# A grouped convolution and a gated feed-forward layer: another order in the prologue, and half A one chunk ahead in the down phase

### What is the reference?

```python
def cond(x, c, weight, c_weight, bias):          # x: 128 x 32 x 512, c: 128 x 128
    out = lax.conv_general_dilated(x, weight, (1,), [(4, 4)], feature_group_count=4,
                                   dimension_numbers=('NCH', 'OIH', 'NCH'))   # 9 taps, 8 channels a group
    return out + einsum('nd,od->no', c, c_weight)[:, :, None] + bias[None, :, None]
def ffn(h):                                      # W_gate, W_up: 1376 x 512, W_down: 512 x 1376
    return (silu(h @ W_gate.T) * (h @ W_up.T)) @ W_down.T
y = x + ffn(cond(x, cond_128, fside_S_0))        # all float32
```

### Which lines change?

The convolution of the first group goes ahead of the first weights on GpSimd and in the queue; its transposes alternate between two banks, and are issued two steps ahead. Of the first group's staging half B's DMAs of chunks 1 to 3, and the bias loads, are issued by ScalarE's queue. The first S3 sum moves to GpSimd; the later groups' sums move from GpSimd to VectorE, all in halves of a tile. The down weights are loaded into the four tiles that held the gate and up weights, in place of two of their own; the ring has 16 slots, not 14. In groups after the first the down units are ordered with half A one chunk ahead of half B, and in all groups unit 1 is split before the last chunk's gating is done. The residual of x is loaded into the gated operand's own tiles as they come free, not into the staging and mixing tiles.

```diff
-    NS = 14
+    NS = 16
-    NDOWN = 2
+    NDOWN = NNAT
     def units(g):
-        return ([(f, 0) for f in range(FC)] + [(f, 1) for f in range(FC)] if g == 0 else
-                [(f, half) for f in range(FC) for half in range(2)])
+        if g == 0:
+            return [(f, 0) for f in range(FC)] + [(f, 1) for f in range(FC)]
+        return [(0, 0)] + [unit for f in range(FC - 1) for unit in ((f + 1, 0), (f, 1))] + [(FC - 1, 1)]
+        def down_nat(f):
+            return w_nat[:, (f + 2) % NDOWN, 0:L].rearrange("d (q f) -> d q f", q=KC)
-        def res_at(g, tt):
-            return mix[:, tt, :] if g == 0 and tt < OB else stage[:, tt // OB, tt % OB, :]
+        def res_at(tt):
+            return g_all[:, tt, 0, :]
+        def xt_bank(grp, k):
+            return chain_ps[0] if grp == 0 and k % 2 == 1 else xt_ps
+        def ahead(g, m):
+            steps = (("split", RAW_A1), ("split", RAW_A2), ("split", RAW_B2), ("sum", K_S1), ("split", K_S1), ("sum", K_S3),
+                     ("split", K_S3), ("sum", K_S2), ("split", K_S2), ("sum", K_S4), ("split", K_S4))
+            n = m - (FC if g == 0 else 3)
+            return steps[n] if g + 1 < G and 0 <= n < len(steps) else (None, None)
...
             def load_down(f):
                 if f >= NDOWN:
                     sp.wait_ge(down_turned, f - NDOWN + 1)
+                else:
+                    sp.wait_ge(permuted[f % 2], FC - 1 + f // 2)
...
+            def load_res(g, tt):
+                sp.wait_ge(g_lo_done, UNITS * g + units(g).index((tt, 0)) + 1)
+                sp.dma_start(res_at(tt), x[:, g * 2 * OB + tt, :]).then_inc(res_loaded[tt], LD)
...
             load_x(0, 1)
             load_nat(0)
             load_x(0, 2)
+            load_x(0, 3)
             load_nat(1)
-            load_x(0, 3)
             stage_chunk(0, 0)
+            stage_chunk(0, 1, range(OB))
+            stage_chunk(0, 2, range(OB))
             load_nat(2)
-            stage_chunk(0, 1)
-            save_products(0)
+            stage_chunk(0, 3, range(OB))
             sp.wait_ge(x_blocked, 2)
             load_x(1, 0)
-            stage_chunk(0, 2)
-            stage_chunk(0, 3)
+            save_products(0)
             load_nat(3)
...
+                    if g == 0 and f == FC - 2:
+                        for early in range(NDOWN):
+                            load_down(early)
-                    if g == 0 and f >= FC - NDOWN:
-                        load_down(f - FC + NDOWN)
+            def mix_h_first(q):
                 for half in range(2):
+                    pool.wait_ge(staged[half][q], LD * OB)
+                pool.tensor_tensor(s_first[K_S3][:, q, :], stage[:, 0, q, :], stage[:, 1, q, :], ALU.subtract).then_inc(s_done[K_S3], 1)
...
-            permute(0)
             block_x(0, 1)
             block_x(0, 2)
             block_x(0, 3)
-            permute(1)
+            permute(0)
             block_x(0, 4)
             block_x(0, 5)
-            mix_t(0)
             block_x(0, 6)
             block_x(0, 7)
+            permute(1)
+            mix_t(0)
+            mix_h_first(0)
             mix_t_lo(0)
+            mix_h_first(1)
...
-                if g + 1 < G:
-                    mix_h(g + 1)
...
             turn_x(0, 0)
             toep_products()
+            turn_x(0, 1)
             for k in range(STEPS):
-                if k < STEPS - 1:
-                    turn_x(0, k + 1)
-                if k == 1:
-                    turn_gate(0)
-                if k == 2:
-                    turn_up(0)
-                if k == 5:
-                    turn_gate(1)
-                if k == 6:
-                    turn_up(1)
                 if k == 0:
                     conv_head(0)
+                if k + 2 < STEPS:
+                    turn_x(0, k + 2)
+                if k == 3:
+                    turn_gate(0)
+                if k == 4:
+                    turn_up(0)
                 conv_step(0, k)
+            turn_gate(1)
+            turn_up(1)
...
+            def stage_second(i):
+                act.wait_ge(conv_out, 2 * i + 3)
+                for o in range(OB, CG):
+                    act.dma_start(stage[:, 1, i, (o - OB) * P:(o - OB + 1) * P], win_first[o:P:CG, i, :, :]).then_inc(staged[1][i], LD)
...
-                if 2 <= k <= 5:
-                    prepare(0, k - 2)
+                if 3 <= k <= 6:
+                    prepare(0, k - 3)
                 if k in (4, 6):
-                    split_h(0, RAW_A1, k // 2 - 2)
-                    split_h(0, K_S3, k // 2 - 2)
+                    stage_second(k // 2 - 1)
...
+            def mix_h(g, kind, q):
+                a1, a2, b1, b2 = (stage[:, half, i + q, :] for half in range(2) for i in (0, 2))
+                if kind == K_S1:
+                    dve.wait_ge(staged[1][q], LD * OB * (g + 1))
+                    dve.wait_ge(hc_done[RAW_B2], hc_count(g, q))
+                    dve.tensor_tensor(b2, b1, b2, ALU.add).then_inc(s_done[K_S1], 1)
...
+                    if last:
+                        split_g(g, 1)
...
-                for m in range(1, UNITS):
+                for m in range(2, UNITS):
                     split_g(g, m)
                     if g == 0 and m < FC:
                         split_down(m)
-                    if ahead.get(m) is not None:
-                        split_h(g + 1, ahead[m])
+                    step, kind = ahead(g, m)
+                    for q in range(2):
+                        if step == "split":
+                            split_h(g + 1, kind, q)
+                        elif step == "sum":
+                            mix_h(g + 1, kind, q)
```

### What did one profiled run look like?

One profiled execution on the slowest core, in us unless ns is written; L12 is line 12 of the kernel. 1 busy time (PEld: TensorE's weight loads), 2 busy tenths in 40 slices (PEclk: granted clock), 3 DMA queues, 4 the chain that ended last, 5 costly groups with the idle time before them and its releaser, 6 DMA issues.

```text
span 828.8 us, 10248 instructions
## 1 busy us (share of the span) xinstructions
PE 763.9 (92%) x3451; PEld 617.8 (75%) x3451; DVE 444.7 (54%) x664; ACT 273.2 (33%) x498; POOL 131.7 (16%) x141
## 2 busy tenths in 40 slices
PE   4658999996789999999899999999899999998998
PEld 3446888884667778888678878888678888886886
DVE  2777587774239454455582554555682444554223
ACT  2335455552234123332342223332342133223121
POOL 3423445530006010100060000100050000000000
PEclk7968999999799999999999999999999999999999
DMA  5355467653787766766635486766536486676502
GB/s 157 110 156 193 154 226 241 222 180 120 220 296 236 273 203 194 208 186 183 190 102 183 158 258 193 209 183 188 167 102 200 156 258 197 193 192 176 166 26 102
DMA packets 114259, 152.38 MB, mean 184 GB/s; under 512 B 11712, under 2 KB 49760, under 8 KB 114208
## 3 DMA queue, kind: packets, MB, share of 16 engines
q1 hardware_dynamic: 114208, 151.72, 59.2%
HBM read 108.95 MB, written 34.34 MB: 173 GB/s over the span
## 4 chain that ended last, share of the span: by engine, by line
PE 84%; DVE 8%; DMA 4%; issue 2%; SPq 2%; ACT 1%; POOL 1%; DVEq 0%; ACTq 0%; POOLq 0%
PE bank L661 49%; PE bank L693 26%; PE bank L581 3%; PE bank L576 2%; DMA down_nat<-in_L_ffn_W_down 2%; DVE g_lo L936 2%; PE bank L556 2%; DVE hc_lo L936 2%; DMA w_nat<-in_L_ffn_W_gate 1%; DVE ring L936 1%; PE bank L617 1%; DVE stage L1119 1%; PE bank L599 1%; PE bank L590 1%; SPq L330 0%
## 5 line engine op out<-in xcount | busy, mean ns | idle before, releaser
L661 PE MATMUL bank<-hc_hi,ring 128*128 128x512 f32 (+1 forms) x1232 | 388.6, 397 | 10.0 <-DVE hc_lo L936 8.0
L661 PEld LDWEIGHTS bank<-hc_hi,ring 128*128 128x128 f32 (+1 forms) x1232 | 226.3, 187 | 62.1 <-issue 7.2
L661 PE MATMUL bank<-hc_lo,ring 128*128 128x512 f32 (+1 forms) x616 | 242.6, 394 | 0.0
L693 PE MATMUL bank<-ring,g_hi 128*128 128x512 f32 (+1 forms) x704 | 223.0, 398 | 11.5 <-DVE g_lo L936 11.5
L693 PEld LDWEIGHTS bank<-ring,g_hi 128*128 128x128 f32 (+1 forms) x704 | 133.5, 192 | 41.9 <-DVE g_lo L936 14.1
L753 ACT ACTIVATE mix<-bank 128x512 f32<-128x512 f32 (+1 forms) x132 | 78.9, 597 | 222.6 <-PE bank L661 222.6
L693 PE MATMUL bank<-ring,g_lo 128*128 128x512 f32 (+1 forms) x352 | 139.0, 395 | 0.0
L661 PEld LDWEIGHTS bank<-hc_lo,ring 128*128 128x128 f32 (+1 forms) x616 | 115.1, 187 | 27.2
L936 DVE TENSOR_TENSOR g_lo<-g_all,g_hi 128x512 fp32r<-128x512 f32 (+1 forms) x88 | 75.2, 858 | 88.8 <-ACT g_hi L753 88.8
L753 ACT ACTIVATE g_hi<-g_all 128x512 fp32r<-128x512 f32 (+1 forms) x88 | 55.0, 629 | 129.3 <-PE bank L693 129.3
L1087 DVE TENSOR_TENSOR mix<-bank,mix 128x512 f32<-128x512 f32 (+1 forms) x44 | 30.4, 691 | 94.8 <-ACT mix L859 94.8
(11 more groups left out here) (102 smaller groups left out, 582.3 us busy)
## 6 DMA issues: line engine op xcount, KB each, us to landing
ring<-saved SPq DMA_DIRECT2D x319, 256.0 KB, 2.9
saved<-ring SPq DMA_DIRECT2D x99, 256.0 KB, 2.1
stage<-in_x SPq DMA_DIRECT2D x28, 256.0 KB, 5.3
out_y<-stage SPq DMA_DIRECT2D x28, 256.0 KB, 3.5
x_in<-in_x SPq DMA_DIRECT2D x13, 512.0 KB, 4.9
stage<-win SPq DMA_DIRECT2D x96, 64.0 KB, 2.1
w_nat<-in_L_ffn_W_gate SPq DMA_DIRECT2D x10, 256.0 KB, 2.9
w_nat<-in_L_ffn_W_up SPq DMA_DIRECT2D x10, 256.0 KB, 3.4
```

The source lines that it names most:

```text
L661: mm = pe.matmul(bank[0:w, :], wt, hv, start=fresh and q == 0 and t == 0, stop=q == 1 and t == 2, skip_group_check=not fresh)
L693: mm = pe.matmul(acc(half, tt)[:], gs, wd, start=f == 0 and t == 0, stop=f == FC - 1 and t == 2)
```

### How fast was the old version?

| what | value |
|---|---|
| median of 3 runs | 831.62 us (831.24 to 832.51) |
| profiled execution | 830.57 us, span 828.8 us |
| TensorE (PE) busy | 763.9 us, 92% |
| VectorE (DVE) busy | 444.7 us, 54% |
| ScalarE (ACT) busy | 273.2 us, 33% |
| GpSimd (POOL) busy | 131.7 us, 16% |
| chain that ended last | PE 84%, DVE 8%, DMA 4%, issue 2% |
| mean traffic | 184 GB/s |

### What happened to the run time?

Run time went down by 6.0%.

The changed kernel takes 781.80 us (median of four runs, 780.97 to 782.24) against 832.07 us for the kernel before (same number of runs); the ratio is 0.9398, with a 95% interval of 0.9372 to 0.9423.

What follows compares the result with a forecast made beforehand. The prediction took TensorE, busy for 764 of the 829 us span, to bound the kernel. Its terms 12 + 9.5 + 11 = 32.5 us lead from 831.6 to about 799 us, with a range of 786 to 814.

Steps and rivals of the forecast that it cites:

- Down weights: counted 12 us: First group's down phase: four buffers filled early remove 12 of TensorE's 16.0 us of waits for transposed down weights.
- the discount of 4 us for a nearly saturated DMA: First down phase: same bytes in less time raise DMA share from 0.74 to near 0.9, so only 12 of 16 us count.
- Later down phases: counted 9.5 us: Down matmuls' 11.5 us wait for the gated operand's split: half A's one-chunk lead and moved sums win 9.5 us.
- the sums' move to VectorE: Down phases: sums no longer run on GpSimd beside VectorE's splits; part of the 9.5 us, with no size of its own.
- Prologue: counted 11 us: Kernel's start: TensorE's idle time, including 7.7 us for a block of x behind a weight tile, yields 11 us.
- The low clock behind the stops: TensorE's time at a lower clock can be won; granted clock 0.67 noted from 40 to 60 us, no separate size.

### Why the time fell by more than was forecast

**The main cause of the outcome.** TensorE sets the time, and before the change it stopped for results that stood late in another engine's program or in SyncE's queue; most of the longer stops were paid again, because the matmuls behind them ran at half the clock. Between the two traces TensorE's idle time falls by 36.6 us and its busy time, for the same matmuls, by 12.5 us. Put back one at a time, the parts cost: two tiles for the first group's down weights, with a queue that waits for the last gating ahead of the third load, 20.0 us (801.80 against 781.80 us); order, split and sums of the later groups' down phases 11.6 us (793.38 us); the late read of the convolution head 7.7 us (789.46 us); the prologue 5.1 us (786.94 us). That is 44.4 of the 50.3 us.

**Down weights: counted 12 us, measured 20.0.** The forecast took 12 of the 16.0 us that TensorE waited for the first group's down weights. The mechanism was right: too few tiles, and a queue that waits in order. With two tiles alone in place of four the kernel took 793.45 us (+11.7), with two tiles and the queue's wait for the last gating 801.80 us. Two steps failed. The first is the discount of 4 us for a nearly saturated DMA: in the kernel after the stretch from 200 to 220 us moves 371 and 397 GB/s, its DMA share reads 1.05 and 1.06, and TensorE is busy for all of it. So the loaded DMA cost nothing here, with four tiles ahead of their use. The trace of the kernel before had a stretch of that kind, with a share of 1.01 and TensorE busy for all ten microseconds:

```profile
660.00:670.00 10.00, 10.00 (x45) 8.28 (x45) 4.66 (x7) 3.14 (x6) 0.00 (x0) 1.00 1.01 363
```

On the Trainium skill's page "DMA: Bandwidth & Descriptors", section "Where 436 GB/s comes from", about 358 GB/s, a stack's 716 GB/s halved between two cores, is what binds transfers between HBM and SBUF. This traffic is of that kind, on one core alone, and the trace goes above the figure with up to 406 GB/s in four microseconds, so the measurement decides.

The second is that the stop was priced by its length alone. With the queue's wait put back, a stop of 7.7 us is followed by a unit of 4.87 us in place of 2.76, at a granted clock of 0.50, and the busy time from the first down unit to that of the next group rises by 5.2 us (189.8 against 184.6).

**Later down phases: counted 9.5 us, measured 11.6.** The forecast took 9.5 of the 11.5 us that TensorE waited for the split of the gated operand. It said that unit 1, the second unit of each later down phase, waits because half B of chunk 0 is the last thing made. That is wrong: it is made in the first chunk. Its split stood behind the last chunk's gating in VectorE's program, and its banks were read by that gating. With the old order and an early split TensorE still stopped three times until the gating (6.5 us, 790.35 us in all); with the new order and a late split it stopped three times for the split (7.7 us, 793.32 us). The change works because it does both. The forecast also took part of the gain to come from the sums' move to VectorE; with the sums alone back on GpSimd the kernel took 782.48 us, no measurable difference. Splits do slow down beside GpSimd: with order, late split and sums all put back, their mean from 218 to 240 us is 1012 and 1062 ns against 689 and 683 ns. The Trainium skill's page "SBUF — State Buffer", section "Who interferes with whom", says that a VectorE instruction with two inputs in SBUF contends with a GpSimd instruction that reads SBUF; the trace agrees with it. But TensorE did not wait for them: beyond the three stops at the head (7.7 us) no wait for a split came back, where the kernel before had 11.5 us. That 9.5 lies near 11.6 is partly luck: it counts stops in the middle of the phases that did not come back, and no low clock, which did.

**Prologue: counted 11 us, measured 5.1.** The forecast's third term was the block of x that waited for a weight tile, and the staging behind the convolution. With the whole prologue put back a stop of 8.0 us for the block of x returned, but the changed prologue has other waits in exchange: for the load of the condition 6.0 us in place of 3.6, and two new ones of 1.7 and 1.5 us, for the first blocks of x and for the split of a weight table of the convolution. The traces show 10.3 us ahead of the first down phase, and the count looked right by accident: the difference is another stop, which the forecast put at nothing although the waits of the kernel before listed it (total us, times, longest us):

```profile
PE bank L576 <- DVE head L1017: 4.7, 3, 3.5
```

VectorE read the convolution head only after the weight work of the next chunk, and with that place alone put back the kernel took 789.46 us: 4.3 us of waits and 3.4 us more busy time, with a granted clock of 0.60 and 0.55 behind the longest stop.

**The sum.** The forecast of 32.5 us fell 17.8 us short of the measured 50.3. Against the runs the down weights were 8.0 us too small, the read of the convolution head, counted as nothing, 7.7 us, the later down phases 2.1 us too small and the prologue 5.9 us too large; 5.9 us were put back by no run. With either of the first two counted out, the time would have stayed inside the range. The low clock behind the stops runs through all these terms: the forecast named it, but its sum has no term for it, and between the traces it is 12.5 us of busy time.

**What stays open.** The 5.9 us hold only if the parts add, and no run put two of these four parts back together. The waits point at what is missing, without a test: the stops in the middle of the down phases, 11.5 less 7.7 us, came back in no run, and all runs kept the sums in halves of a tile; and the down weights were waited for 16.0 us before, but 15.1 us with two tiles and the queue's wait, where four residual loads ahead of the third down load were not put back. The ring of 16 slots was not tested by itself.

### What carries over to other kernels?

Price a stop of TensorE from the trace as idle time plus what the matmuls behind it take more than the same matmuls elsewhere; the change in TensorE's busy time between two runs of equal work is that second part. Take it between the same two landmarks, not over the whole span: in two executions with the same prologue the prologue alone was busy for 138.6 and 140.9 us. Ask of each stop whether its releaser is late by its own work or by its place in a program: a read of 0.31 us, placed behind another chunk's work, cost 7.7 us here. Where two conditions end at almost the same time (a split and a bank), lifting one of them gives little: here 3.0 us or nothing of 11.6. A high DMA share was no cost here while four tiles lay ahead of their use.

### What did the runs show of the hardware that was not expected?

The clock price of a stop is not in proportion to its length. With the old order of units put back, TensorE stopped for 2.2 us at the same place of three groups: behind one stop the granted clock read 0.65 over four microseconds, behind the other two 1.00. With the late split put back the stops were 2.6 us, and the clock fell behind all three (0.57, 0.64 and 0.76). With two tiles for the down weights, six stops of at most 2.3 us, 10.0 us in all, added 2.9 us to TensorE's busy time between the first down unit of the first group and that of the next. With the late read of the convolution head, three stops, 4.3 us in all and the longest 3.1 us, added 3.4 us, and the granted clock stayed at 0.55 from 80 to 84 us although TensorE was busy throughout. The DMA engines moved 397 GB/s over ten microseconds beside a TensorE that never stopped, where the kernel before reached 363 GB/s in the best of its stretches of that length.
